# Expert layers: rows fetched and results scattered tile by tile through a table, in place of a scatter ahead and a gather behind

### What is the reference?

```python
# layer 0: 8 experts, 2 of them per token, width 256 (gated, clipped, biased)
scores = softmax(flat @ router_weight.T + router_bias)
topk_vals, topk_idx = top_k(scores, K)
out = sum over the token's K experts e of  w[t, e] * ffn_e(flat[t])
# layer 1: 8 experts, 1 per token, width 1024, gelu
# layer 3: 16 experts, 4 per token, width 352, gated silu,
#          plus a shared expert of width 2 * 352 for every token
h = h + out
```

### Which lines change?

The normalised rows are written to DRAM densely, in token order (shifted by one block, so that table entries that no choice fills still name a row). For each block and choice VectorE builds two one-hot tiles (the row within a tile, and the tile, times the choice's number), and TensorE sums their products into a table: which choice stands in which row of which tile. In layers 0 and 1 this runs ahead of the tiles; in layer 3 five products go into each turn of the first half of the shared expert. The one-hot buffers, six of each, lie in tiles that are otherwise used later (`yg`, `y`). From the table each tile's rows are fetched by an indirect DMA, and each tile's outputs are scattered by an indirect DMA into a buffer in the order of choices and tokens; both are issued by GpSimd. The outputs are then read back densely, block by block, by SyncE. The clearing of the slot rows falls away.

```diff
+    YB = 2 if kind == "silu" else 4
+    RB, PER = 6, 5
+    LAST = -(-B * K // PER)
+    xd, yd = core.token_rows.ap(), core.choice_rows.ap()
+    by_choice = yd[P:P + K * B * P, :].rearrange("(k b p) d -> p b k d", k=K, p=P)
...
+            def choices(b):
+                if b >= YB:
+                    sp.wait_ge(added, b - YB + 1)
+                sp.dma_start(yg[:, b % YB * K:b % YB * K + K, :], by_choice[:, b, :, :]).then_inc(choices_in[b % YB], 16)
...
+            sp.wait_ge(stored[0], 16 * ((NT + 1) // 2))
+            sp.wait_ge(stored[1], 16 * (NT // 2))
+            for b in range(B):
+                choices(b)
+                if ES and 2 <= b < B - 2:
+                    load(B + NT, b + 2)
...
         def _(pool):
...
-            for b in range(B):
-                for k in range(K):
-                    pool.indirect_dma_start(
-                        out=xd[0:NT * P, :], out_offset=bass.IndirectOffsetOnAxis(ap=slot[:, b, k:k + 1].bitcast(U32), axis=0),
-                        in_=xn[:, b, :], in_offset=None,
-                    ).then_inc(scattered, 16)
...
-            for b in range(B):
-                if b >= 2:
-                    pool.wait_ge(added, b - 1)
-                for k in range(K):
-                    pool.indirect_dma_start(
-                        out=yg[:, (b % 2) * K + k, :], out_offset=None, in_=yd[0:NT * P, :],
-                        in_offset=bass.IndirectOffsetOnAxis(ap=slot[:, b, k:k + 1].bitcast(U32), axis=0),
-                    ).then_inc(gathered[b % 2], 16)
+            first = B if ES else 0
+
+            def fetch(n):
+                if first + n >= 2:
+                    pool.wait_ge(xT_full, first + n - 1)
+                pool.indirect_dma_start(
+                    out=xs[:, n % 2, :], out_offset=None, in_=xd[:, :],
+                    in_offset=bass.IndirectOffsetOnAxis(ap=token_row[:, n:n + 1].bitcast(U32), axis=0),
+                ).then_inc(rows_in[n % 2], 16)
+
+            for n in range(3):
+                fetch(n)
+            for n in range(NT):
+                if n:
+                    pool.wait_ge(stored[(n - 1) % 2], 16 * ((n - 1) // 2 + 1))
+                pool.wait_ge(y_ready, first + n + 1)
+                pool.indirect_dma_start(
+                    out=yd[:, :], out_offset=bass.IndirectOffsetOnAxis(ap=choice_row[:, n:n + 1].bitcast(U32), axis=0),
+                    in_=y[:, n % 2, :], in_offset=None,
+                ).then_inc(stored[n % 2], 16)
+                if n + 3 < NT:
+                    fetch(n + 3)
...
         def _(pe):
...
+            def place(lo, hi):
+                for i in range(lo, hi):
+                    pe.wait_ge(table_ready, i + 1)
+                    pe.matmul(psL[:, 0:NT], at_row[:, i % RB, :], in_tile[:, i % RB, :], start=i == 0, stop=i == B * K - 1).then_inc(table_used, 1)
+
+            if not ES:
+                place(0, B * K)
...
                     if has_second:
                         tr_x(n + 2, par)
+                    if name == "before" and n > 0:
+                        place(min(PER * (n - 1), B * K), min(PER * n, B * K))
                     down(n, e)
...
         def _(dve):
...
+            def place(lo, hi):
+                for i in range(lo, hi):
+                    k, b = i // B, i % B
+                    if i >= RB:
+                        dve.wait_ge(table_used, i - RB + 1)
+                    dve.tensor_scalar(at_row[:, i % RB, :], row_ids[:, :], row_f[:, b, k, :], None, ALU.is_equal)
+                    dve.tensor_scalar(in_tile[:, i % RB, :], row_ids[:, 0:NT], tile_f[:, b, k, :], ids[:, i:i + 1],
+                                      ALU.is_equal, ALU.mult).then_inc(table_ready, 1)
+
+            def rows_of_tiles():
+                dve.wait_ge(table_used, B * K)
+                chain.step(dve.tensor_scalar(choice_row[:, :], psL[:, 0:NT], row_id[:, :], None, ALU.max))
+                dve.tensor_scalar(token_row[:, :].bitcast(U32), choice_row[:, :].bitcast(U32), B * P - 1, None, ALU.bitwise_and).then_inc(slots_ready, 1)
+
+            if not ES:
+                place(0, B * K)
+                rows_of_tiles()
```

More of the change, by code:

```diff
@@ L298, in _ @@
                 sp.dma_start(dst, src).then_inc(late_weights_in, 16)
[L299 to L302, removed]
+            sp.wait_ge(late_weights_in, LATE)
             if skewed:
-                sp.wait_ge(late_weights_in, LATE)
                 for b in range(B):
@@ L1004, in moe @@
     banks = {"swiglu": [(0, 512)], "gelu": [(0, 512), (512, 1024)], "silu": [(0, I), (I, 2 * I)]}[kind]
-    xd, yd = core.slot_rows.ap(), core.slot_outputs.ap()
+    YB = 2 if kind == "silu" else 4
[3 more added lines that the diff above has]
+    by_choice = yd[P:P + K * B * P, :].rearrange("(k b p) d -> p b k d", k=K, p=P)
     ctx, sb, ps, sem = stage(nc, nm)
@@ L1016, in moe @@
         tile_id = sb("tile_id", [1, NT, 1])
-        consts = [(wr[:, :, :], ins[nm + "_wr"].rearrange("(c p) n -> p c n", p=P)),
+        row_ids, row_id, ids = sb("row_ids", [P, P]), sb("row_id", [P, 1]), sb("ids", [P, B * K])
+        consts = [(row_ids[:, :], ins["row_ids"].partition_broadcast(P)), (row_id[:, :], ins["row_id"]),
+                  (ids[:, :], ins["choice_ids"][:, 0:B * K]), (wr[:, :, :], ins[nm + "_wr"].rearrange("(c p) n -> p c n", p=P)),
                   (r_b[:, :], ins[nm + "_rb"].partition_broadcast(P)),
@@ L1027, in moe @@
         y = sb("y", [P, 2, D])
-        yg = sb("yg", [P, 2 * K, D])
+        yg = sb("yg", [P, YB * K, D])
         lent_hT, lent_y = hT[:, :, :].rearrange("p n t -> p (n t)"), y[:, :, :].rearrange("p u d -> p (u d)")
         lent_yg = yg[:, :, :].rearrange("p k d -> p (k d)")
+        at_row = lent_yg[:, 0:RB * P].rearrange("p (r n) -> p r n", r=RB)
+        in_tile = lent_y[:, 0:RB * NT].rearrange("p (r n) -> p r n", r=RB)
         masks = lent_yg[:, 0:K * B * E].rearrange("p (k b e) -> p k b e", k=K, b=B)
@@ L1040, in moe @@
             small += [sb(n_, [P, B * 4])[:, :] for n_ in ("gbest", "gsum", "gmask", "gtmp", "gpick")]
-        earlier_tiles = sb("earlier_tiles", [P, B + 1, E])
+        earlier_at = max(K * B, NT) * E
+        earlier_tiles = lent_yg[:, earlier_at:earlier_at + (B + 1) * E].rearrange("p (b e) -> p b e", e=E)
         tiles, start = sb("tiles", [P, E]), sb("start", [P, 1, E])
@@ L1045, in moe @@
         slot_f, slot = sb("slot_f", [P, B, K]), sb("slot", [P, B, K], I32)
+        row_f, tile_f = sb("row_f", [P, B, K, 1]), sb("tile_f", [P, B, K, 1])
+        choice_row, token_row = sb("choice_row", [P, NT], I32), sb("token_row", [P, NT], I32)
         eid_cmp = lent_yg[0:1, 0:NT * E].rearrange("p (n e) -> p n e", e=E)
-        eid_f, eid = sb("eid_f", [1, NT]), sb("eid", [1, NT], I32)
+        eid_f, eid = lent_hT[0:1, 0:NT], sb("eid", [1, NT], I32)
         xs = xTr[:, :, :, :].rearrange("p u c t -> p u (c t)")
@@ L1071, in moe @@
         w_ready = sem("w_ready")
-        scattered = sem("scattered")
-        x_in = [sem("x_in0"), sem("x_in1")]
+        table_ready, table_used, xn_out = sem("table_ready"), sem("table_used"), sem("xn_out")
+        x_in, rows_in = [sem("x_in0"), sem("x_in1")], [sem("rows_in0"), sem("rows_in1")]
         xT_full, xT_ready, up_full, act_full, hid_ready = sem("xT_full"), sem("xT_ready"), sem("up_full"), sem("act_full"), sem("hid_ready")
@@ L1077, in moe @@
         stored = [sem("stored0"), sem("stored1")]
-        gathered = [sem("gathered0"), sem("gathered1")]
+        choices_in = [sem(f"choices_in{i}") for i in range(YB)]
         pick_added, added = sem("pick_added"), sem("added")
@@ L1106, in _ @@
                 sp.dma_start(bias[:, :, :].rearrange("k e n -> k (e n)"), flat).then_inc(bias_in, 16)
[L1107 to L1122, removed]
-                for n in range(4):
[L1124 to L1137, removed]
@@ new lines, in load @@
+            def load(base, n):
+                if base + n >= 2:
+                    sp.wait_ge(xT_full, base + max(n - 1, 0))
+                sp.dma_start(xs[:, n % 2, :], xn[:, n, :]).then_inc(x_in[n % 2], 16)
+            def choices(b):
+                if b >= YB:
+                    sp.wait_ge(added, b - YB + 1)
+                sp.dma_start(yg[:, b % YB * K:b % YB * K + K, :], by_choice[:, b, :, :]).then_inc(choices_in[b % YB], 16)
+            if ES:
+                sp.wait_ge(logits_full, B)
+                for n in range(B):
+                    load(0, n)
@@ new lines, in _ @@
+            for e in range(E):
+                sp.wait_ge(w_in[e], 32)
+                sp.sem_inc(w_ready, 1)
+            sp.sem_inc(w_ready, NT)
+            if ES:
+                sp.wait_ge(y_full, B)
+                sp.dma_start(up_w[:, E, :, :], ins[nm + "_w1"][E + 1].rearrange("(c p) n -> p c n", p=P)).then_inc(w_in[E + 1], 16)
+                sp.dma_start(down_w[:, E, :, :], ins[nm + "_w2"][E + 1].rearrange("(c p) n -> p c n", p=P)).then_inc(w_in[E + 1], 16)
+                for n in range(4):
```

(96 more changed lines are left out.)

### What does the profiler show before the change?

One profiled execution on the slowest core, in us unless ns is written; L12 is line 12 of the kernel. 1 busy time (PEld: TensorE's weight loads), 2 busy tenths in 40 slices (PEclk: granted clock), 3 DMA queues, 4 the chain that ended last, 5 costly groups with the idle time before them and its releaser, 6 DMA issues. The chain is left out here.

```text
span 3148.3 us, 46143 instructions
## 1 busy us (share of the span) xinstructions
PE 2364.8 (75%) x15293; PEld 1742.2 (55%) x15309; DVE 1717.9 (55%) x4178; ACT 924.3 (29%) x2174; POOL 486.1 (15%) x437
## 2 busy tenths in 40 slices
PE   4972783699996699365666347888868847799996
PEld 2762341588885366234555336555656645577764
DVE  4873343455555011349999954558957764222235
ACT  2750221355552111031222111112257821122221
POOL 5533003121111100200000011100010005200015
PEclk9995997799997799685555556899989968899999
DMA  5003112532235200110000000000046664211224
GB/s 178 2 2 130 57 56 69 161 94 81 81 92 190 92 27 25 41 54 17 11 11 7 0 16 28 32 1 0 0 164 229 228 234 152 86 62 62 63 74 123
DMA packets 225565, 238.79 MB, mean 76 GB/s; under 512 B 18684, under 2 KB 203260, under 8 KB 223356
## 3 DMA queue, kind: packets, MB, share of 16 engines
q1 hardware_dynamic: 213890, 205.26, 20.1%
q0 software_dynamic: 11520, 31.47, 3.2%
HBM read 132.25 MB, written 102.33 MB: 75 GB/s over the span
## 5 line engine op out<-in xcount | busy, mean ns | idle before, releaser
L1275 PE MATMUL f_up_ps<-f_up_w,f_xT 128*128 (+1 forms) x1228 | 462.6, 515 | 1.8 <-ACT f_xT L1181 1.8
L1291 PE MATMUL f_y_ps<-f_down_w,f_hT 128*128 (+3 forms) x1190 | 295.2, 388 | 15.9 <-DVE f_hT L1434 15.9
L1275 PEld LDWEIGHTS f_up_ps<-f_up_w,f_xT 128*128 128x128 f32 x1228 | 223.1, 195 | 138.7 <-issue 69.0
L1432 DVE TENSOR_SCALAR f_hT<-f_hT_ps 128x256 f32<-128x256 f32 (+1 forms) x196 | 93.2, 485 | 374.0 <-PE f_hT_ps L1281 374.0
L1291 PEld LDWEIGHTS f_y_ps<-f_down_w,f_hT 128*128 128x128 f32 (+1 forms) x1190 | 213.7, 191 | 50.0 <-DVE f_hT L1434 12.8
L1162 POOL DMA_INDIRECT f_yg<-slot_outputs,f_slot x112 | 107.4, 959 | 823.2 <-DMA slot_outputs<-f_y 767.8
L1740 PE MATMUL dn_scores<-dn_qT,dn_kT 32*128 32x128 f32 x512 | 124.9, 417 | 139.0 <-DVE dn_upper L1779 80.1
L1740 PEld LDWEIGHTS dn_scores<-dn_qT,dn_kT 32*128 32x128 f32 x512 | 107.2, 306 | 157.9 <-DVE dn_upper L1779 74.5
L1423 DVE TENSOR_TENSOR f_hid<-f_gate,f_up_ps 128x352 f32<-128x352 f32 x111 | 57.7, 520 | 243.4 <-ACT f_gate L1195 243.3
L778 DVE SCALAR_TENSOR_TENSOR a_prob<-a_ring,a_e 128x512 f32<-128x512 f32 x128 | 80.9, 684 | 183.4 <-PE a_ring L570 146.5
L1771 ACT ACTIVATE dn_decay<-dn_decays,dn_neg_G 128x128 f32<-128x128 f32 x256 | 73.0, 368 | 322.8 <-PE dn_decays L1750 322.8
(11 more groups left out here) (357 smaller groups left out, 4880.1 us busy)
## 6 DMA issues: line engine op xcount, KB each, us to landing
a_e<-a_skew SPq DMA_DIRECT2D x32, 1024.0 KB, 5.8
a_skew<-a_g SPq DMA_DIRECT2D x16, 2048.0 KB, 7.4
f_xTr<-slot_rows SPq DMA_DIRECT2D x141, 128.0 KB, 2.0
slot_outputs<-f_y SPq DMA_DIRECT2D x141, 128.0 KB, 1.7
a_skew<-a_g SPq DMA_DIRECT2D x16, 1024.0 KB, 4.7
f_up_w<-in_f_w SPq DMA_DIRECT2D x18, 704.0 KB, 10.5
slot_rows<-zeros SPq DMA_DIRECT2D x1, 10112.0 KB, 28.8
f_up_w<-in_f_w SPq DMA_DIRECT2D x8, 1024.0 KB, 14.3
```

The costliest lines, as they stand in the source:

```text
L1275: mm = pe.matmul(out, xT[:, c, :], up_w[:, e, c, lo:hi], start=c == 0 and not biased, stop=c == DC - 1)
L1291: mm = pe.matmul(psY[:, 0:D], hT[0:m, j, :], down_w[0:m, e, j, :], start=j == 0 and not biased, stop=j == NI - 1)
L1432: i_ = dve.tensor_scalar(hT[:, lo:hi, :], psH[:, c, 0:hi - lo, :], 1.0, None, ALU.mult)
```

### How fast was the old version?

| | us |
|---|---|
| time, median of 3 runs (lowest to highest) | 3145.74 (3145.43 to 3147.4) |
| the profiled execution's own time | 3150.39 |
| its span in the profile | 3148.3 |
| TensorE (PE) matmul busy | 2364.8 (75%) |
| VectorE (DVE) busy | 1717.9 (55%) |
| ScalarE (ACT) busy | 924.3 (29%) |
| GpSimd (POOL) busy | 486.1 (15%) |

### Faster or slower?

Run time went up by 9.3%.

The changed kernel takes 3438.28 us, median of 4 runs (3430.99 to 3443.2), against 3145.78 us before: a ratio of 1.0932, with a 95% interval of 1.0916 to 1.0947. That is 292.5 us slower; 115 us were forecast, with a range that ended at 3335 us.

What follows compares the result with a forecast made beforehand. Bounds: GpSimd's issue while rows are scattered and gathered, TensorE's order of work while tiles run. Terms: -90 us removed, +158 and +47 us from the loop, +115 us in all, so 3260 us; range 3175 to 3335 us.

Steps and rivals of the forecast that it cites:

- The direction: Whole kernel: +115 us, so 3260 us; slower 0.88, within 0.2% 0.02, faster by over 0.2% 0.10.
- hide the loop: Second expert layer: its turn of almost 10 us is longer than the loop through GpSimd, so its tiles lose nothing.
- the length of the loop: Last layer 6.3 us against turns of 4.3, +158 us; first layer 6.0 against 4.8, +47 us.
- copy of y: Loop in the last expert layer: copying a tile's output y takes 0.5 us.
- issue of the scatter: Loop in the last expert layer: GpSimd takes 1.3 us to issue the output scatter.
- fetch, until the transposes start: Loop in the last expert layer: 2.7 us until the fetch issued behind the scatter lands.
- transposes and down product, until the copy starts: Loop in the last expert layer: about 0.5 us of transposes and three down products at 0.39 us.
- hand-overs not counted above: Loop in the last expert layer: 0.2 us of hand-overs in each turn.
- The gains: Outside the loop, all three expert layers: scatters and gathers replaced by table, fetches and dense reads, -90 us in sum.
- first layer, ahead of the tiles: First expert layer: a table (about 11 us) and one fetch replace the 32 scatters, 27 us off.
- middle layer, ahead: Second expert layer, half the choices: table and fetch in place of scatters take 12 us off.
- last layer, ahead: Last expert layer: scatters cost only 14 us of idle, and the table's 64 products eat most of that gain.

### Why was the prediction right in its direction and wrong in its size?

**The cause.** The changed kernel is slower because each tile's fetch was issued behind a scatter that waits for an output, while the transposes that need the fetch stand, in TensorE's program, ahead of the down product that makes the next output. Output, scatter, fetch, transposes, down product and the next output so form a loop that must be gone round once a turn. Issuing the same indirect DMAs with the fetch ahead of that wait, and changing nothing else, took the kernel from 3438.3 to 3075.0 us: the loop then has two turns to go round in, and the tiles fall back to 4.9 and 4.3 us a turn. With that order the change is 2.3% faster than the kernel before.

**The direction was right, by the right mechanism.** The prediction set the loop against the 4.3 us of a turn in the last expert layer and called the kernel slower. The layer in the middle, with turns of almost 10 us, was said to hide the loop, and did: its tiles took 230 us, against 226.

**The step that failed is the length of the loop.** It was put at 6.3 us in the last layer and 6.0 in the first, 158 + 47 = 205 us in all. The tiles took 7.5 and 8.0 us a turn, and lost 250 + 124 = 374 us. In a turn of the last layer at full clock the terms were (those of the forecast add up to 6.4, written as 6.3):

| term | forecast, us | measured, us |
|---|---|---|
| copy of y | 0.5 | 0.37 |
| issue of the scatter | 1.3 | 1.29 |
| fetch, until the transposes start | 2.7 | 2.75 |
| transposes and down product, until the copy starts | 1.7 | 1.86 |
| hand-overs not counted above | 0.2 | 0.78 |
| sum | 6.4 | 7.05 |

What was missed in the last layer is, first, the hand-over to GpSimd: 0.78 us from the end of ScalarE's copy to the start of the scatter, where 0.2 had been put down. The trace of before already held such a one: VectorE's last slot operation ended at 276.79 us (276.61 and 0.18 long), and the first scatter started at 277.66, 0.87 us later. Second, the down product: three at 0.39 us, 1.2 us, were counted, but 0.39 us is the mean length of one record in the trace, records overlap, and a turn has six, busy for 1.48 us (the transposes ahead of them, put at 0.5, took 0.27). Third, the clock: with TensorE idle for 2 us in the mean turn ahead of the transposes, the granted clock was 0.90 in these tiles, where it had been 0.99. The stretch from transposes to copy took 1.86 us at 2.4 GHz and 3.36 us a turn earlier at 1.2 GHz (2902.02 to 2905.38). Of the 92 us missed in this layer about 59 are the longer loop at full clock (79 turns of 7.05 instead of 6.3 us, an estimate from one turn); with six products that nobody reads put into TensorE's gap the clock stood at 0.99 and the tiles took 23 us less, 7.2 us a turn instead of 7.5. The Trainium skill (TensorE: Matmul & The Clock Gate, Part 1) says that TensorE is throttled to 1.2 GHz by default and that activity releases it; the trace agrees, since filling the gap brought the clock from 0.90 back to 0.99.

**In the first layer the same step failed by more.** A turn of 7.66 us, at full clock, had 1.29 for the scatter's issue, 2.80 for the fetch, 2.42 from the transposes to the copy of y, 0.37 for the copy and 0.78 to the next scatter. The 2.42 had been put at about 1.3: two down products at 0.39 us were counted, where four records were busy for 1.13, and the bias product and the waits between transposes, bias and down product were not counted. In a turn at half clock the same stretch took 3.38 us (383.52 to 386.90), and the mean clock in these tiles was 0.76.

**The gains were sized well in the sum.** About 90 us were forecast outside the loop. All stages but the tiles of the first and last expert layers came out 80 us shorter, and with the fetch issued ahead of the wait the whole kernel was 72 us shorter than before. By place: first layer, ahead of the tiles 24 us (forecast 27), behind them 30 (26); middle layer, ahead 0.5 (12), behind 18 (12); last layer, ahead 4 us lost (nothing or little gained), behind 15 (12). That the sum came so near is in part luck: the 12 us missed in one place and the 4 lost in another are partly made up by three places that gave more than forecast. The one large miss is ahead of the middle layer's tiles. There the table is ready early, and the first fetched rows have landed by about 1101 us (an estimate: issue at 1098.28 and the median of 2.7), but TensorE's first transposes wait until 1111.84 for the biases on their way through DRAM. The edit leaves their load as it is; it is issued 58.2 us after the layer's first rstd, 52.5 in the kernel before, and no run shows why. The changed kernel's timeline:

```profile
1094.67 2.31 PE L1268 MATMUL f_logits_ps<-f_y,f_yg 128*128 128x23 f32 x10
1098.28 1.05 POOL L1157 DMA_INDIRECT f_xTr<-token_rows,f_token_row  x1 [38.49 <-DVE f_token_row L1444]
1108.08 0.25 SPq L1113 DMA_DIRECT2D f_bias<-bias_parts  x1
1111.84 0.66 PE L1288 MATMUL f_x<-ident,f_xTr 128*128 128x128 f32 x2 [14.87 <-DMA f_bias<-bias_parts]
```

**What it was not.** Not GpSimd's throughput: it was 26% busy in the slow tiles (149.8 us in 580) and 45% busy, with the same work, when the tiles ran at TensorE's pace (151.7 us in 340). Not the transfers either: a fetch landed 2.7 to 2.8 us (median) after its issue in the changed kernel and in the three others measured from it. The Trainium skill (DMA: Bandwidth & Descriptors, Anatomy of one DMA — SWDGE (gpsimd) path) gives about 2.0 us plus bytes over 436 GB/s for a DMA issued by GpSimd. For 128 KB that would be an estimate of 2.3 us; the scatter's median of 2.4 agrees, the fetch's 2.7 is a little longer. It was latency in a ring: with one term of 1.29 us taken out (fetch issued ahead of the scatter, behind the same wait) the kernel took 3247.5 us, 191 less, of which 177 lie in the tiles of the first and last layers.

**Where the 0.78 us come from.** No run varied the hand-over, but the traces show what it goes with: how many waits stand ahead of the DMA in GpSimd's program. From the second tile on a scatter stands behind two, for the landing of the scatter before it and for y; where y came last, 133 of these 136 scatters started 0.75 to 0.78 us after the copy, the other three later still. The first scatter of a layer stands behind the wait for y alone, and in all three layers it started 0.27 us after the copy. The changed kernel's last layer, first tile and next:

```profile
2772.09 0.37 ACT L1228 COPY f_y<-f_y_ps 128x256 f32<-128x256 f32 x1 [0.79 <-PE f_y_ps L1316]
2772.74 1.00 POOL L1168 DMA_INDIRECT choice_rows<-f_y,f_choice_row  x1 [9.90 <-ACT f_y L1228]
...
2778.65 0.37 ACT L1228 COPY f_y<-f_y_ps 128x256 f32<-128x256 f32 x1 [0.95 <-PE f_y_ps L1316]
2779.80 0.99 POOL L1168 DMA_INDIRECT choice_rows<-f_y,f_choice_row  x1 [4.79 <-ACT f_y L1228]
```

In the kernel before, the gathers that had to wait for VectorE's addition, one wait, all started 0.26 us after it (30 of them); its first scatter, 0.87 us after the slot operation, stands behind two. That the second wait is the cause, and what the kernel would gain without it, no run shows.

### What carries over to other kernels?

When a load and a store move to one in-order queue, write the queue's program beside the consumer's and look for a ring: a prefetch that stands behind a store waits for what the store waits for. Add up the ring with every hand-over in it and set it against the turn; if it is longer, put the prefetch ahead of the wait before anything else is tuned. Take the hand-over from the trace (end of the releaser to start of the released), at a place with the same waits ahead of it, and read the granted clock too: here the gap on TensorE cost clock as well as time.

### What did the runs show of the hardware that was not expected?

- GpSimd started an indirect DMA 0.78 us after the copy that released it where two waits stood ahead of it, and 0.27 us after where one did. SyncE in the kernel before issued its store 0.18 us after the same copy (copy 2900.22 to 2900.59 us, store at 2900.77). Routing a tile's output through GpSimd cost this on top of 1.29 us of issue.
- Work that nobody reads made the kernel slightly faster, 3438.3 to 3424.8 us: six extra products a turn, in TensorE's gap, raised the granted clock of the last layer's tiles from 0.90 to 0.99 and took 0.3 us off their mean turn.
